# Scattering sorted token rows: two scatters in flight, and rows made six per tile around the gate product

## The chip, the cores and the metric

The kernel runs on one core of a Trainium2 chip. The metric is the device time of one execution in microseconds (us). Its engines work side by side, each through its own queue of instructions in order: TensorE (PE), VectorE (DVE), ScalarE (ACT), GpSimd (POOL) and SyncE (SP), which only issues transfers. They wait for each other on semaphores; a transfer raises its semaphore by 16 when it has landed.

## The reference

Four layers run over 2048 tokens of width 512. The change lies in the last, a mixture of experts with a shared expert:

```
xf = layernorm(x)                                   # 2048 x 512
top 2 of 8 experts per token, by softmax(xf @ gate_w) + expert_bias
token_idx = the 4096 (token, expert) pairs, sorted by expert
routed_in = xf[token_idx] * top_scores_sorted[:, None]
h = silu(ragged_dot(routed_in, w1, counts)) * ragged_dot(routed_in, w3, counts)
routed_out = ragged_dot(h, w2, counts)
out = silu(xf @ sw1) * (xf @ sw3) @ sw2             # the shared expert
out = out.at[token_idx].add(routed_out)
x = x + tanh(g_ffn[1]) * out
```

The two layers of attention type and the first feed-forward layer come before it and aren't touched.

## The kernel before

The last layer treats its work in tiles of 128 tokens. Tiles 0 to 15 are the shared expert's, over all tokens in their own order. Tiles 16 to 54 (39 of them) are the routed ones: rows of the tensor `xs1_sorted` in HBM, sorted by expert and each expert padded to whole tiles. The profile calls this tensor `xs_sorted`.

For a tile t TensorE does in turn: the transposes of tile t+1 ("turn"), the 24 matmuls of gate and up for tile t (`d_up`, called up here), the transposes of the gate product of t-1 (`d_mid`, "mid") and the 12 matmuls of the down projection of t-2 (`d_down`, "down"). ScalarE rounds the transposed tile (`dxh`), applies silu to the gate (`dsg`) and copies results out. VectorE makes the low part of the transposed tile (`dxl`), the gate product (`d_mul`, which writes `dmid`), and the low part of the transposed product (`d_hid`, which writes `dhl`). up(t) waits until the product of t-1 is made, and turn(t+1) until `dxl` of t is.

The router's choice is known in the middle of the shared expert, at tile `LATE` = 9. In tile 10 VectorE works out each token's two places in the sorted order (`places()`). From then on it also makes the sorted rows, between its other work: `rows(count)` makes the next `count` of 32 pieces, where piece n = 2t+k holds the normalized tokens of tile t times their score for their k-th choice (128 rows of 512 elements). There are eight buffers for pieces, and piece n waits until scatter n-8, the last reader of its buffer, has landed (`s_rsc[n % 8]`). GpSimd sends each piece to its places with an indirect transfer, 256 KB each; it waits only until the piece is made (`s_row`).

Per tile from 11 on VectorE makes four pieces ahead of the gate product and three behind it, so the last comes in tile 14. `results()` stands behind the pieces of tile 13 and works out which expert each routed tile has. SP stores the results of the shared tiles to HBM, and behind the store of tile 13 it waits for all 32 scatters and then loads the first two routed tiles (`load(TT)`, `xsd<-xs_sorted`). TensorE turns tile 16 ahead of down(15). Behind the scatters GpSimd has the casts of the next experts' weights (`w_all`), which begin once up(15) is through.

Of the kernel before, what the change touches and what calls it, by code (L numbers as in the profile page):

```python
# [46 lines left out]
LATE = 9  # L47
# [24 lines left out]
def program(nc, x, tok, ctx, g_xattn, g_ffn, su_ug, su_dp, wscale_ug, wscale_dp, w_up, w_gate, w_down,  # L72
            wkv_w, wkv_u, gate_w, w1, w2, w3, sw1, sw2, sw3, expert_bias, consts, out):
    es = ExitStack()
    with es:
        def sem(name):
            return es.enter_context(nc.semaphore(name))
# [268 lines left out]
        s_rsc = [sem(f"s_rsc{i}") for i in range(8)]  # L346
# [16 lines left out]
        def wait(eng, s, v):  # L363

            if not isinstance(v, int) or v > 0:
                eng.wait_ge(s, v)
# [149 lines left out]
        def _(pool):  # L516
# [169 lines left out]
            for b in range(1, NB):  # L686
# [6 lines left out]
                for c in range(DC):  # L693
                    n = DC * (b - 1) + c
# [48 lines left out]
            for t in range(TT):  # L743
                for k in range(2):
                    n = 2 * t + k
                    pool.wait_ge(s_row, n + 1)
                    pool.indirect_dma_start(xs1_dram, bass.IndirectOffsetOnAxis(ap=slw[:, k, t:t + 1], axis=0),
                                            rows_at[n % 8], None).then_inc(s_rsc[n % 8], 16)

# [698 lines left out]
        def _(dve):  # L1448
# [27 lines left out]
            n = E0 * TT  # L1476
# [53 lines left out]
            def statistics(q, signed=False):  # L1530
                for i in range(4 * q, 4 * q + 4):
                    last = dve.bn_stats(stats[:, i, :], xres[:, i, :])
                chain(last)
                deviations(q, signed)
# [115 lines left out]
            def norm(out_ap, in_ap, t, scale):  # L1650
                return dve.tensor_scalar(out_ap, in_ap, mv[:, t, 0:1], scale, ALU.subtract, ALU.mult)

            def front(n):

                decay = tab[:, T_DEC + n % DC:T_DEC + n % DC + 1]
                dve.wait_ge(s_ck, n + 1)
                chain(dve.tensor_tensor_scan(co[:, 1:513], decay.broadcast_to([P, 512]), bank[6][:, :], LOWEST, ALU.add, ALU.max))
                wait(dve, s_cl, 2 * n)
                wait(dve, s_cm, n)
                dve.scalar_tensor_tensor(out=cd[:, :], in0=bank[6][:, :], scalar=decay, in1=co[:, 0:512],  # L1660
                                         op0=ALU.subtract, op1=ALU.subtract).then_inc(s_cf, 1)

            def sums(n):
                e = ce[n % 2]
                dve.wait_ge(s_ce, 3 * n + 3)
                dve.wait_ge(s_cv, n + 1)

                wait(dve, s_cr, n if n <= NU - DC + 1 else n - 1)
                chain(dve.tensor_tensor(cev[:, :], bank[7][:, :], e[:, 1, :], ALU.mult))
                wait(dve, s_cna, n)  # L1670
                dve.tensor_tensor_scan(cp[:, 1:513], e[:, 0, :], cev[:, :], 0.0, ALU.mult, ALU.add)
                chain(dve.tensor_tensor_scan(cq[:, 1:513], e[:, 0, :], e[:, 1, :], 0.0, ALU.mult, ALU.add))
                wait(dve, s_cy, n)
                dve.tensor_tensor(cnum[:, :], bank[7][:, :], e[:, 2, :], ALU.mult).then_inc(s_cn, 1)
                chain(dve.tensor_tensor(e[:, 2, :], e[:, 2, :], cq[:, 0:512], ALU.add))

            def invert(n):
                e = ce[n % 2]
                dve.reciprocal(e[:, 2, :], e[:, 2, :]).then_inc(s_cd, 1)

            def add_out(n, bk):
                b, c = divmod(n, DC)
                dve.wait_ge(s_cr, n + 1)
                x_part = xres[:, 4 * b:4 * b + 4, c * P:(c + 1) * P]
                dve.scalar_tensor_tensor(out=x_part, in0=bank[bk][:, :].rearrange("p (i c) -> p i c", i=4), scalar=gates[:, 1:2],
                                         in1=x_part, op0=ALU.mult, op1=ALU.add).then_inc(s_co, 1)
# [16 lines left out]
            for g in range(NG):  # L1703
                b, k = divmod(g, NK)
                j, f = divmod(k, 2)
                n = DC * (b - 1)
# [50 lines left out]
            def d_x(t):  # L1757
                dve.wait_ge(s_dxh, t + 1)
                dve.tensor_tensor(dxl[t % 2][:, :, :].rearrange("p k n -> p (k n)"), bank[0][:, :],  # L1759
                                  f32(dxh[t % 2][:, :, :]).rearrange("p k n -> p (k n)"), ALU.subtract).then_inc(s_dxl, 1)  # L1760

            def d_mul(t):
                dve.wait_ge(s_dsg, t + 1)
                wait(dve, s_dmT, t - 1)
                if t < HELD:
                    dve.tensor_copy(lg[:, t, :], bank[2][:, HID:G_W]).then_inc(s_lg, 1)
                dve.tensor_tensor(dmid[t % 2][:, :], bank[3][:, 0:HID], dsg[:, :], ALU.mult).then_inc(s_dmid, 1)  # L1767

            def d_hid(t):
                dve.wait_ge(s_dhh, t + 1)  # L1770
                dve.tensor_tensor(dhl[t % 2][:, :, :].rearrange("p k n -> p (k n)"), bank[1][0:HP, :],
                                  f32(dhh[t % 2][:, :, :]).rearrange("p k n -> p (k n)"), ALU.subtract).then_inc(s_dhl, 1)
# [41 lines left out]
            def places():  # L1814
                dve.wait_ge(s_rank1, 1)
                n = E1 * TT
                chain(dve.tensor_copy(base1[:, :], bank[5][:, 0:n + E1]))
                rank = base1[:, 0:n].rearrange("p (e i) -> p i e", i=TT)
                chain(dve.tensor_tensor(cmp1[:, :, :], base1[:, n:n + E1].unsqueeze(2).broadcast_to([P, E1, TT]),
                                        cst[:, C_THR:C_THR + TT].unsqueeze(1).broadcast_to([P, E1, TT]), ALU.is_gt))  # L1820
                chain(dve.tensor_reduce(nt1[:, :], cmp1[:, :, :], AX.X, ALU.add))

                chain(dve.tensor_scalar(nt1[:, :], nt1[:, :], 1.0, None, ALU.max))
                chain(dve.tensor_tensor_scan(tend1[:, :], ones[:, 0:E1], nt1[:, :], 0.0, ALU.mult, ALU.add))
                chain(dve.tensor_tensor(tst1[:, :], tend1[:, :], nt1[:, :], ALU.subtract))
                chain(dve.tensor_scalar(tst1[:, :], tst1[:, :], float(P), None, ALU.mult))
                chain(dve.tensor_tensor(rank, rank, tst1[:, :].unsqueeze(1).broadcast_to([P, TT, E1]), ALU.add))
                for k in range(2):
                    chain(dve.tensor_tensor(tmp8[:, :, :], rank, sel[k][:, :, :], ALU.mult))
                    chain(dve.tensor_reduce(slf[:, k, :], tmp8[:, :, :], AX.X, ALU.add))  # L1830
                dve.tensor_copy(slw[:, :, :], slf[:, :, :]).then_inc(s_slot1, 1)
# [14 lines left out]
            def rows(count):  # L1846

                for n in range(rows_done[0], min(2 * TT, rows_done[0] + count)):
                    t, k = divmod(n, 2)
                    wait(dve, s_rsc[n % 8], 16 * (n // 8))  # L1850
                    norm(rows_at[n % 8], xres[:, t, :], t, rsc[:, k, t:t + 1]).then_inc(s_row, 1)
                rows_done[0] = min(2 * TT, rows_done[0] + count)
# [5 lines left out]
            for t in range(TT):  # L1858
                if HELD - 4 < t <= HELD:
                    r = t + 3  # L1860
                    dve.wait_ge(s_lp, r - HELD + 1)
                    dve.tensor_copy(lg[:, r, :], bank[5][:, (r - HELD) * E1:(r - HELD + 1) * E1]).then_inc(s_lr, 1)
                if t + 1 < TT:
                    d_x(t + 1)
                if t in VALUE_T:
                    sums(NU - DC + VALUE_T.index(t))
                if t > LATE + 1:
                    rows(4)
                d_mul(t)
                if t == LATE + 1:  # L1870
                    places()
                    rows(4)
                if t in KEY_T:
                    front(NU - DC + KEY_T.index(t))
                if t in BACK_T:
                    add_out(NU - DC + BACK_T.index(t), 5)
                if t == LATE - 1:
                    dve.wait_ge(s_co, NU)
                    statistics(NB - 1, True)
                if t >= 1:  # L1880
                    d_hid(t - 1)
                if t in VALUE_T:
                    invert(NU - DC + VALUE_T.index(t))
                if t == LATE:
                    scores()
                    choice()
                if t == LATE + 1:
                    rows(4)
                if t > LATE + 1:
                    rows(3)  # L1890
                if t == LATE + 4:
                    results()
            d_hid(TT - 1)
# [77 lines left out]
```

## Time and profile before

| | |
|---|---|
| median of 3 timed runs | 1345.48 us (1344.13 to 1347.64) |
| the profiled execution | 1356.95 us, its span 1355.3 us |
| TensorE busy | 1260.3 us, 93% of the span |
| VectorE, ScalarE, GpSimd busy | 654.7, 446.5 and 409.6 us |
| mean granted clock of TensorE | 0.971 of full speed |
| the 32 scatters (L747) | 34.9 us on GpSimd, mean 1091 ns |

The span goes from the first to the last instruction; 1.65 us lie around it. Times in the trace are counted from the span's start. An engine's "idle before" is the time that it stood still ahead of an instruction, with what released it. "Issue" means that nothing the profile shows held it; "remote" means that the releaser is another core or a queue that it doesn't know.

### The profile page before, as it was taken

The numbers are of one execution on the slowest core, as the hardware profiler recorded it, in microseconds if no ns is written. First come the engines' busy times: TensorE is split into PE (matmuls) and PEld (weight loads), VectorE is DVE, ScalarE is ACT, GpSimd is POOL, SyncE is SP. The second block draws the span as 40 slices with busy tenths as digits, with TensorE's granted clock in tenths as the row PEclk, the third lists the DMA queues.
The fourth block names the chain that finished last, engine by engine and source line by source line (L and its number), as shares of the span: only waits on it lengthen the run. The fifth ranks groups of instructions, "written<-read, shape, count | busy, mean of one in ns | idle before, by whom it ended". The sixth has DMA issues, their size and how long they took to land.

```text
span 1355.3 us, 18346 instructions
## 1 busy us (share of the span) xinstructions
PE 1260.3 (93%) x6226; PEld 1064.6 (79%) x6227; DVE 654.7 (48%) x1104; ACT 446.5 (33%) x755; POOL 409.6 (30%) x333
## 2 busy tenths in 40 slices
PE   5999989999999999999999979997999999999970
PEld 4788868888888888888888868886788888888860
DVE  6555356544356656565465466765232232223216
ACT  3333342233243523443343347550222222222210
POOL 2221112000022211321244142257656240017844
PEclk8999999999999999999999989998999999999985
DMA  6821367554649855885966231155445242224447
GB/s 199 273 86 56 102 217 287 186 196 175 225 182 347 302 221 194 331 306 194 273 251 221 68 89 39 33 183 202 170 136 186 78 159 74 74 76 154 141 155 256
DMA packets 88395, 240.42 MB, mean 177 GB/s; under 512 B 8300, under 2 KB 35144, under 8 KB 76040
## 3 DMA queue, kind: packets, MB, share of 16 engines
q1 hardware_dynamic: 64824, 160.19, 32.9%
q0 software_dynamic: 23040, 79.08, 18.1%
q8 instruction: 41, 0.67, 0.2%
q10 hardware_dynamic: 464, 0.27, 0.1%
q14 instruction: 26, 0.21, 0.0%
HBM read 163.75 MB, written 75.76 MB: 177 GB/s over the span
## 4 chain that ended last, share of the span: by engine, by line
PE 86%; DVE 4%; DMA 3%; issue 3%; ACT 1%; another core or an unknown queue 1%; POOL 1%; ACTq 0%; SPq 0%; DVEq 0%
PE bank L1160 26%; PE bank L1330 19%; PE bank L1188 12%; PE bank L1368 10%; PE bank L1085 4%; PE bank L1105 4%; PE bank L1115 2%; PE bank L1297 2%; PE bank L1348 1%; PE bank L1132 1%; DMA fin_high<-y_all,slr 1%; PE bank L1071 1%; DVE wl L1507 1%; POOL fin_high L777 1%
## 5 line engine op out<-in xcount | busy, mean ns | idle before, releaser
L1160 PE MATMUL bank<-xTh,G 128*128 128x512 f32 x1024 | 278.6, 397 | 1.8 <-DVE xTl L1613 1.8
L1330 PE MATMUL bank<-W,dxh 128*128 (+2 forms) x880 | 207.6, 378 | 23.8 <-DVE dmid L1767 11.5
L1160 PEld LDWEIGHTS bank<-xTh,G 128*128 128x128 f32 x1024 | 188.8, 188 | 42.6 <-issue 3.4
L1330 PEld LDWEIGHTS bank<-W,dxh 128*128 128x128 f32 x880 | 164.6, 192 | 40.4 <-issue 25.1
L1188 PE MATMUL bank<-DN,bhh 128*128 128x512 f32 x512 | 157.9, 390 | 0.0
L1160 PE MATMUL bank<-xTl,G 128*128 128x512 f32 x512 | 137.3, 390 | 0.0
L1368 PE MATMUL bank<-W,dhh 112*128 (+1 forms) x440 | 126.6, 410 | 5.4 <-issue 5.1
L1635 DVE SCALAR_TENSOR_TENSOR bs<-bank,tab,bs 128x512 f32<-128x512 f32 x64 | 47.5, 742 | 160.9 <-PE bank L1160 160.9
L1767 DVE TENSOR_TENSOR dmid<-bank,dsg 128x448 f32<-128x448 f32 x55 | 34.2, 622 | 177.8 <-ACT dsg L970 173.4
L1188 PEld LDWEIGHTS bank<-DN,bhh 128*128 128x128 f32 x512 | 96.2, 188 | 21.3 <-issue 1.7
L1160 PEld LDWEIGHTS bank<-xTl,G 128*128 128x128 f32 x512 | 96.1, 188 | 20.7
L1188 PE MATMUL bank<-DN,bhl 128*128 128x512 f32 x256 | 103.8, 405 | 0.0
L970 ACT ACTIVATE dsg<-bank 128x448 f32<-128x448 f32 x55 | 30.0, 545 | 220.9 <-PE bank L1330 213.2
L858 ACT ACTIVATE bhh<-bs 128x512 fp32r<-128x512 f32 x64 | 40.3, 629 | 185.3 <-DVE bs L1635 185.3
L1330 PE MATMUL bank<-W,dxl 128*128 (+2 forms) x440 | 100.9, 372 | 0.0
L1368 PEld LDWEIGHTS bank<-W,dhh 112*128 112x128 f32 x440 | 80.1, 192 | 21.7 <-issue 6.5
L1330 PEld LDWEIGHTS bank<-W,dxl 128*128 128x128 f32 x440 | 85.5, 194 | 7.3
L638 POOL TENSOR_TENSOR W<-wst,W 128x1792 fp32r<-128x1792 f32 (+1 forms) x21 | 89.7, 4271 | 0.7
L852 ACT ACTIVATE bs<-bank,tab 128x512 f32<-128x512 f32 x64 | 44.1, 689 | 136.2 <-PE bank L1160 136.2
L1759 DVE TENSOR_TENSOR dxl<-bank,dxh 128x512 fp32r<-128x512 f32 x55 | 37.8, 687 | 92.8 <-ACT dxh L952 92.8
L523 POOL TENSOR_TENSOR rstd<-vare,cst 128x4 f32<-128x4 f32 x12 | 12.4, 1032 | 228.5 <-DVE vare L1528 228.5
L980 ACT ACTIVATE dys<-bank 128x512 f32<-128x512 f32 x55 | 32.9, 598 | 130.0 <-PE bank L1368 102.7
(250 smaller groups left out, 1989.9 us busy)
## 6 DMA issues: line engine op xcount, KB each, us to landing
G<-gate_up_split SPq DMA_DIRECT2D x48, 1024.0 KB, 7.0
DN<-down_split SPq DMA_DIRECT2D x24, 1024.0 KB, 4.9
wst<-in_L_ffn_w POOLq DMA_DIRECT2D x24, 896.0 KB, 5.9
gate_up_split<-G SPq DMA_DIRECT2D x16, 1024.0 KB
y_all<-dys SPq DMA_DIRECT2D x55, 256.0 KB
xs_sorted<-zero POOLq DMA_DIRECT2D x3, 3328.0 KB, 20.8
xsd<-xs_sorted SPq DMA_DIRECT2D x39, 256.0 KB, 3.0
down_split<-DN SPq DMA_DIRECT2D x8, 1024.0 KB
```

What stands on the lines that cost most here:

```text
L638: pool.tensor_tensor(w_place(Wl, slot, p, width), w_rows(p, width), f32(w_place(Wh, slot, p, width)), ALU.subtract)\
L852: act.activation(bs[g % 2][:, :], bank[0][:, :], ACT.Silu, scale=tab[:, T_WGT + g % NK:T_WGT + g % NK + 1]).then_inc(s_bs, 1)
L858: act.activation(bhh[g % 2][:, :], bs[g % 2][:, :], ACT.Copy).then_inc(s_bhh, 1)
L1085: mm = pe.matmul(bank[2 + t % 2][:, :], a[t % 2][:, k, :], w[:, bass.ds(ex * DC + k, 1), :], start=(n == 0), stop=(n == 3 * DC - 1))
L1105: mm = pe.matmul(bank[4 + t % 2][:, :], a[t % 2][:, k, :], w[:, bass.ds(ey * DC + k, 1), :], start=(n == 0), stop=(n == 3 * DC - 1))
L1160: mm = pe.matmul(bank[m][:, :], G[:, c % 2, f, h, m, i, :], a[b % 2][:, i, :], start=(n == 0), stop=(n == 3 * DC - 1))
L1188: mm = pe.matmul(bank[2 + i][:, :], a[g % 2][:, i * P:(i + 1) * P], DN[:, c % 2, f, h, :], start=(k == 0 and n == 0), stop=(k == NK - 1 an ...
L1330: mm = pe.matmul(bank[o][:, 0:width], a[par][:, k, :], w[:, bass.ds(slot, 1), at + k * step:at + k * step + width].rearrange("p a n -> p ( ...
L1368: mm = pe.matmul(bank[4][:, :], a[par][:, k, :], w[0:HP, bass.ds(slot, 1), W_2 + k * D:W_2 + (k + 1) * D].rearrange("p a n -> p (a n)"), s ...
L1635: dve.scalar_tensor_tensor(out=bs[g % 2][:, :], in0=bank[1][:, :], scalar=tab[:, T_WUP + g % NK:T_WUP + g % NK + 1], in1=bs[g % 2][:, :], ...
L1759: dve.tensor_tensor(dxl[t % 2][:, :, :].rearrange("p k n -> p (k n)"), bank[0][:, :], f32(dxh[t % 2][:, :, :]).rearrange("p k n -> p (k n) ...
L1767: dve.tensor_tensor(dmid[t % 2][:, :], bank[3][:, 0:HID], dsg[:, :], ALU.mult).then_inc(s_dmid, 1)
```

## The change

GpSimd's scatter n waits, beside its piece, for the landing of scatter n-2. VectorE makes its pieces otherwise: in each of the tiles 11 to 14 it makes one piece ahead of the gate product, one directly behind it, and four at the tile's end (six per tile, before seven; the last comes in tile 14 as before). Tile 10 has 8 in both.

```
@@ gpsimd
                 for k in range(2):
                     n = 2 * t + k
                     pool.wait_ge(s_row, n + 1)
+                    if n >= 2:
+
+                        pool.wait_ge(s_rsc[(n - 2) % 8], 16 * ((n - 2) // 8 + 1))
                     pool.indirect_dma_start(xs1_dram, bass.IndirectOffsetOnAxis(ap=slw[:, k, t:t + 1], axis=0),
                                             rows_at[n % 8], None).then_inc(s_rsc[n % 8], 16)
@@ vector
                 if t > LATE + 1:
-                    rows(4)
+                    rows(1)
                 d_mul(t)
                 if t == LATE + 1:
                     places()
                     rows(4)
+                if t > LATE + 1:
+                    rows(1)
                 if t in KEY_T:
...
                 if t > LATE + 1:
-                    rows(3)
+                    rows(4)
```

VectorE's queue in tile 11 and the start of tile 12, before. L1651 makes a piece (`row`; `row_164`, `row_165`, `row_193` and `row_194` are the buffers of pieces 4 to 7), L1759 is `dxl`, L1767 the gate product, L1771 `dhl`:

```order
L1759 TENSOR_TENSOR dxl_159<-bank,dxh_158 128x512 [waits s_dxh]
L1651 TENSOR_SCALAR row<-xres,mv,rsc 128x512 [waits s_rsc0]
L1651 TENSOR_SCALAR row<-xres,mv,rsc 128x512 [waits s_rsc1]
L1651 TENSOR_SCALAR row<-xres,mv,rsc 128x512 [waits s_rsc2]
L1651 TENSOR_SCALAR row<-xres,mv,rsc 128x512 [waits s_rsc3]
L1767 TENSOR_TENSOR dmid_168<-bank,dsg 128x448 [waits s_dmT,s_dsg]
L1771 TENSOR_TENSOR dhl_171<-bank,dhh_169 112x512 [waits s_dhh]
L1651 TENSOR_SCALAR row_164<-xres,mv,rsc 128x512 [waits s_rsc4]
L1651 TENSOR_SCALAR row_165<-xres,mv,rsc 128x512 [waits s_rsc5]
L1651 TENSOR_SCALAR row_193<-xres,mv,rsc 128x512 [waits s_rsc6]
L1759 TENSOR_TENSOR dxl_161<-bank,dxh_160 128x512 [waits s_dxh]
```

The same place in the changed kernel, whose lines have moved by 3:

```order
L1762 TENSOR_TENSOR dxl_159<-bank,dxh_158 128x512 [waits s_dxh]
L1654 TENSOR_SCALAR row<-xres,mv,rsc 128x512 [waits s_rsc0]
L1770 TENSOR_TENSOR dmid_168<-bank,dsg 128x448 [waits s_dmT,s_dsg]
L1654 TENSOR_SCALAR row<-xres,mv,rsc 128x512 [waits s_rsc1]
L1774 TENSOR_TENSOR dhl_171<-bank,dhh_169 112x512 [waits s_dhh]
L1654 TENSOR_SCALAR row<-xres,mv,rsc 128x512 [waits s_rsc2]
L1654 TENSOR_SCALAR row<-xres,mv,rsc 128x512 [waits s_rsc3]
L1654 TENSOR_SCALAR row_164<-xres,mv,rsc 128x512 [waits s_rsc4]
L1654 TENSOR_SCALAR row_165<-xres,mv,rsc 128x512 [waits s_rsc5]
L1762 TENSOR_TENSOR dxl_161<-bank,dxh_160 128x512 [waits s_dxh]
```

The gate product has moved from behind four pieces (8 to 11) to behind one; piece 14 has moved from tile 11 into tile 12.

GpSimd's scatters of pieces 0 to 5 in the changed kernel:

```order
L750 DMA xs_sorted<-row,slw 4992x512 [waits s_row,s_slot1]
L750 DMA xs_sorted<-row,slw 4992x512 [waits s_row]
L750 DMA xs_sorted<-row,slw 4992x512 [waits s_rsc0,s_row]
L750 DMA xs_sorted<-row,slw 4992x512 [waits s_rsc1,s_row]
L750 DMA xs_sorted<-row_164,slw 4992x512 [waits s_rsc2,s_row]
L750 DMA xs_sorted<-row_165,slw 4992x512 [waits s_rsc3,s_row]
```

Before, all of them but the first wait for `s_row` alone; no scatter has changed its place.

## Rows read from the trace of the kernel before

**Rows 1.** Window: us; busy PE, PEld, DVE, ACT, POOL; granted clock; DMA share; GB/s.
```profile
910.00:920.00 10.00, 4.17 (x18) 3.35 (x18) 5.46 (x12) 1.93 (x4) 7.87 (x8) 0.87 0.54 204
```

**Rows 2.** Chain that ended last, in order: start us, us, what.
```profile
904.17 4.90 PE bank L1330 x24
...
912.30 0.44 PE bank L1297 x4
912.74 5.83 issue
918.57 7.70 PE bank L1330 x24
```

**Rows 3.** VectorE in time: start us, us, what, [idle before <-releaser].
```profile
910.99 0.59 DVE L1651 TENSOR_SCALAR row<-xres,mv,rsc 128x512 f32<-128x512 f32 x1
915.37 0.55 DVE L1651 TENSOR_SCALAR row<-xres,mv,rsc 128x512 f32<-128x512 f32 x1 [3.79 <-DMA xs_sorted<-row,slw]
...
917.82 0.60 DVE L1767 TENSOR_TENSOR dmid<-bank,dsg 128x448 f32<-128x448 f32 x1
...
918.95 1.44 DVE L1651 TENSOR_SCALAR row<-xres,mv,rsc 128x512 f32<-128x512 f32 x3
...
924.26 0.55 DVE L1651 TENSOR_SCALAR row<-xres,mv,rsc 128x512 f32<-128x512 f32 x1 [0.72 <-DMA xs_sorted<-row,slw]
...
943.77 0.17 DVE L1835 TENSOR_SCALAR slf<-slf 128x32 f32<-128x32 f32 x1
...
945.68 0.19 DVE L1842 CAST tex_i<-tex 128x48 int32<-128x48 f32 x1
...
952.12 1.45 DVE L1651 TENSOR_SCALAR row<-xres,mv,rsc 128x512 f32<-128x512 f32 x3
```

**Rows 4.** The scatters on GpSimd: all (ns min/median/max, starts), then single ones in time.
```profile
L747 POOL DMA_INDIRECT xs_sorted<-row,slw x32: 956/962/2453, 907.5 to 955.5; - x32
...
908.90 2.45 POOL L747 DMA_INDIRECT xs_sorted<-row,slw  x1 [0.30 <-issue]
911.66 0.96 POOL L747 DMA_INDIRECT xs_sorted<-row,slw  x1 [0.30 <-DVE row L1651]
...
919.24 1.98 POOL L747 DMA_INDIRECT xs_sorted<-row,slw  x1 [0.30 <-issue]
921.53 0.96 POOL L747 DMA_INDIRECT xs_sorted<-row,slw  x1 [0.30 <-DVE row L1651]
922.79 0.96 POOL L747 DMA_INDIRECT xs_sorted<-row,slw  x1 [0.30 <-issue]
...
947.07 0.96 POOL L747 DMA_INDIRECT xs_sorted<-row,slw  x1 [0.30 <-issue]
952.93 1.01 POOL L747 DMA_INDIRECT xs_sorted<-row,slw  x1 [4.90 <-DVE row L1651]
```

**Rows 5.** TensorE in time, tiles 13 and 14.
```profile
929.69 1.87 PE L1330 MATMUL bank<-W,dxh 128*128 128x448 f32 x8
...
934.66 0.60 PE L1348 MATMUL bank<-cst,dmid 128*112 128x128 f32 x4
...
940.38 2.56 PE L1330 MATMUL bank<-W,dxh 128*128 128x448 f32 x8 [1.89 <-DVE dmid L1767]
```

**Rows 6.** ScalarE in time, around the scatters and near the end.
```profile
939.03 0.54 ACT L970 ACTIVATE dsg<-bank 128x448 f32<-128x448 f32 x1 [7.63 <-remote]
...
950.39 0.60 ACT L980 ACTIVATE dys<-bank 128x512 f32<-128x512 f32 x1 [8.62 <-remote]
...
1322.12 0.60 ACT L980 ACTIVATE dys<-bank 128x512 f32<-128x512 f32 x1 [10.02 <-remote]
```

**Rows 7.** TensorE and SP's queue in time, tile 15 to the turn of tile 16.
```profile
955.54 1.79 PE L1330 MATMUL bank<-W,dxh 128*128 128x448 f32 x8
...
965.13 0.81 SPq L480 DMA_DIRECT2D xsd<-xs_sorted  x2
...
967.79 0.63 PE L1297 MATMUL bank<-cst,xsd 128*128 128x128 f32 x4
```

More of the change, by code:

```diff
@@ L746, in _ @@
                     pool.wait_ge(s_row, n + 1)
+                    if n >= 2:
+                        pool.wait_ge(s_rsc[(n - 2) % 8], 16 * ((n - 2) // 8 + 1))
                     pool.indirect_dma_start(xs1_dram, bass.IndirectOffsetOnAxis(ap=slw[:, k, t:t + 1], axis=0),
@@ L1867, in _ @@
                 if t > LATE + 1:
-                    rows(4)
+                    rows(1)
                 d_mul(t)
@@ L1872, in _ @@
                     rows(4)
+                if t > LATE + 1:
+                    rows(1)
                 if t in KEY_T:
@@ L1889, in _ @@
                 if t > LATE + 1:
-                    rows(3)
+                    rows(4)
                 if t == LATE + 4:
```

## The prediction

> **What bounds the kernel now.** I read the busy time first, then the 40 slices, then the chain that ended last: TensorE is busy for 93% of the span, so a change elsewhere counts only where TensorE stands idle. The change touches one stretch of some 50 us, from 907 to 956 us, in which the 32 scatters go out [rows 4]. There the windows show TensorE busy for 4.17 of 10 us [rows 1], and the chain shows why: a tile of the shared expert takes 8.57 us (904.17 to 912.74: 4.90 for up, the rest for mid, down and turn), but tile 12 starts only after 5.83 us of idle time and then takes 7.70 us for its up instead of 4.90 [rows 2]. The idle time ends with the 24 matmuls' wait for the gate product of tile 11. VectorE made that product at 917.82, because rows 8 to 11 stand ahead of it in its queue and each waits for the scatter that last used its buffer: row 8 went at 910.99, row 9 only at 915.37 [rows 3]. The granted clock of 910 to 920 is 0.87 [rows 1]: part of it was at the lower level (1.2 GHz) after the idle time, and this gives the 2.8 us above 4.90. So the queue of rows costs 8.6 us there.
>
> The scatters themselves start every 1.26 to 1.27 us (921.53, 922.79), except behind three long ones, of which the longest takes 2.45 us and the one at 919.24 takes 1.98 [rows 4]. VectorE is released 2.73 us after scatter 9 began (921.53 to 924.26) [rows 3, 4]: that is the time from issue to landing, as one engine sees it.
>
> A second loss stands in this stretch. TensorE begins the mid transposes of tile 13's stage at 934.66, so up(13) is through; ScalarE, which waits for just that, starts at 939.03, and its next copies of TensorE's results come as late as 950.39 [rows 5, 6]. The releaser is "remote", none that the trace knows. The same shows only once more, at 1322.12, within and behind the train of gathers at the end [rows 6]. Through it tile 14's up starts 1.89 us late [rows 5] and tile 15's not before 955.54 [rows 7].
>
> **Which frame.** The profiled execution took 1356.95 us, 11.5 us over the median of the timed ones (1345.48). Without the late signals the first stretch would run so: up(13) at 929.69 [rows 5], up(14) 8.6 later at 938.3, up(15), which has no turn ahead of it (0.44 less [rows 2]), at 946.5, its end 951.4, then mid, down, mid, down (6.5) to 957.9. Down(13) ends at 954.6 in this, its copy and store(13) follow, and the load of the first sorted tile behind them at about 955.8; it takes 2.66 us to its turn (965.13 to 967.79 [rows 7]): 958.5. The profile has 967.79, so the late signals cost 9.3 us here, and 10 us of wait at 1322.12 cost some more. The 11.5 us between profile and median are most easily these two; I take it that timed runs have little of them, and compute against 958.5. If they have them, that is a rival below.
>
> **The change, part by part.**
> *Rows.* 4 and 3 per tile become 1, 1 and 4. Tile 11's product now stands behind row 8 alone (its wait ended at 910.99): it is made at 911.6 to 912.2, and up(12) starts at 912.74 without idle time or lower clock. That gives back 5.83 + 2.8 = 8.6 us at this place. Most of it is taken again: rows 10 to 13 still stand ahead of dxl(13) and of tile 12's product.
> *The wait.* GpSimd may start scatter n only when n-2 has landed. What VectorE sees at 2.73 us, GpSimd turns into an issue a little later: the last row made it start at about 0.3 us after the row (952.12 plus a third of 1.45, to 952.93 [rows 3, 4]). I take 2.84 us per pair, 1.42 each. Bounds: 1.37 (2.73 for a pair, as quick as VectorE) and 1.50 (2.73 + 0.27). So the wait isn't free: 0.15 us per scatter over today's 1.27, because today's spacing already keeps just two in flight. Behind the waiting scatter on GpSimd stand only further scatters and then the weights of the second expert, whose casts have to wait for up(15) as well, today until 955.54 + 4.9 [rows 7].
> *A straggler counts twice.* Scatter 1 began at 908.90 and released row 9 at 915.37 [rows 3, 4], 6.5 us. Today scatters 2 to 8 go on meanwhile. Now scatter 3 can't start before 915.6 instead of 912.93 (1.27 after 911.66): 2.7 us.
> *Sum for the train.* Scatter 31 starts at 915.6 + 28 x 1.42 = 955.4, plus 1.0 each for the two later long ones [rows 4] = 957.4. It lands 2.7 later, at 960.1; SP's first load waits for all 32, and the turn comes at 960.1 + 2.66 = 962.8.
> *Sum for TensorE.* Row 13 waits for scatter 5: 915.6 + 2.84 + 2.73 = 921.2. With it, dxl(13), row 14 and the product, up(13) starts at 923.7 instead of 921.3. Six rows at 1.42 are 8.5 us, one tile; so up(14) is at 933.2, and with the 2.1 us of results() (943.77 to 945.68 + 0.19 today [rows 3]) ahead of tile 14's product up(15) is at 944.4. Mid, down, mid, down end at 956.1: 2 us earlier than 957.9. TensorE then stands idle until 962.8.
> *What is late next:* no longer a product but the landing of scatter 31. Against 958.5 that is +4.3 us. The idle time of 6.7 us is longer than the 5.83 us that ended in the lower clock [rows 2], so I add the same 2.8 us: +7.1. On the other side the long scatters: the one at 919.24 runs under three rows back to back (918.95, 1.44 us) [rows 3, 4], and the rows now come singly, each behind a landing. If both later ones shrink to 0.96 us, 2.0 us come off: +5.1. I take this, 1345.5 + 5.1 = 1350.6 us. From tile 16 on TensorE is the bound (39 tiles), so the shift stays until the end.
>
> The Trainium skill speaks of the price of a wait for landing. "DMA: Bandwidth & Descriptors", section "Anatomy of one DMA", gives a fixed 2.0 us, most of it the receipt of the write, plus bytes over 436 GB/s. By that an estimate for 256 KB is 2.6 us, 1.30 us each with two in flight; the train would be 3.4 us shorter than with 1.42 and the sum +1.7. The trace's 2.73 to the release decides for me. The same page's rules say to issue early and wait late, which is against this change.
>
> The page "SBUF — State Buffer", section "Who interferes with whom", says that VectorE's fast two-port modes (its tensor_scalar can be in one) lock GpSimd out while it writes descriptors. By that rule single rows make fewer long scatters, as the term of 2.0 us above has it from the rows; no row here shows the lock itself.
>
> **The rivals.**
> *A. The train as above, in timed runs without late signals:* +5.1, own range +1 (interval 1.37, no lower clock) to +9 (1.50, lower clock, long scatters kept). 1346.5 to 1354.5. Chance 0.58.
> *B. The wait costs nothing:* the landing of n-2 comes at 2.55 us, under GpSimd's own two issues, and the straggler is not there in a usual run. Then scatter 31 starts at about 950 and TensorE sets the end: 956.1 against 957.9, and no second idle time, -2 us: 1343.5. For it: two issues (2.53 us) and the landing (2.73) lie only 0.2 us apart. Against it: GpSimd's 0.3 us to wake, and row 9's wait of 3.8 us. It decides for "not slower" from an interval of 1.30 down, with scatter 3 at 913. Chance 0.17.
> *C. The late signals are in the timed runs too and stay:* TensorE's signals wait until the train stops. It stops when rows run out behind tile 14's product (row 26), 5 scatters remain, and the turn comes at about 968, as now (967.79): +0 to +3. Chance 0.12.
> *D. They are there, and scatters with pauses between them end them:* the side that is faster. TensorE reaches 956.1, the turn is at 962.8 instead of 967.79, less up to 2.8 us of lower clock given back: -2.2 to -5, and if the train is as quick as in B, -8: 1337.5 to 1343. For it: signals came back at 950.39, 2.4 us after the last scatter before the pause ended (947.07 + 0.96) [rows 4, 6]. It decides if the median of before holds more than some 4 us of them. Chance 0.13.
>
> **How the numbers follow.** A measurement of this kernel can tell about 0.3%, 4.0 us. Slower by more: two thirds or more of A and a little of C, 0.50. Within: the rest of A, B, most of C, a part of D, 0.37. Faster by more: the better part of D and the edge of B, 0.13. The likeliest single value is 1350.6. The range leaves out the lower two thirds of D and what lies above A: 1342.5 to 1355.
>
> **What would show it.** Right: scatters start about 1.42 us apart, scatter 3 right behind the landing of scatter 1, the last one starts at 955 to 958; up(12) follows at 912.7 without idle time; the turn of tile 16 waits for its load, with more than 4 us of TensorE idle ahead of it. Wrong: if the last scatter starts before 952 (B); if TensorE's turn at tile 16 doesn't wait for the load; if ScalarE's "remote" waits are gone and the median falls (D), or if they are as long as now in the profile while the timed runs differ from my +5 (then my frame was wrong).

## The result, and the profile after

| | before | changed |
|---|---|---|
| timed, median | 1344.81 us (1342.99 to 1347.64, 4 runs) | 1362.87 us (1360.84 to 1368.67, 4 runs) |
| ratio | | 1.0131, 95% interval 1.0112 to 1.0150 |
| the profiled execution | 1356.95 us, span 1355.3 | 1362.26 us, span 1360.6 |
| TensorE busy | 1260.3 us | 1258.0 us |
| first to last scatter | 907.5 to 955.5 | 909.1 to 966.6 |

The change makes the kernel 18 us slower (95% interval 15 to 20). The forecast was 1350.6 us with a range of 1342.5 to 1355: the direction was right, the time is outside the range. In the table the two spans lie only 5.3 us apart; the profile of before is the one with the late signals, and that is taken up with the last experiment but one.

The busy times of the changed kernel hardly moved, as busy times don't show a wait:

```profile
PE 1258.0 (92%) x6226; PEld 1062.6 (78%) x6227; DVE 655.8 (48%) x1104; ACT 446.3 (33%) x755; POOL 407.2 (30%) x333
```

The scatters as a group, with SP's first load of a sorted tile, and what GpSimd was idle for ahead of its scatters (us, times):

```profile
L480 SPq DMA_DIRECT2D xsd<-xs_sorted x39: 320/432/497, 969.5 to 1285.5; - x39
L750 POOL DMA_INDIRECT xs_sorted<-row,slw x32: 954/959/2452, 909.1 to 966.6; - x32
...
  DVE row L1654: 30.8, 23
  DMA xs_sorted<-row,slw: 5.0, 4
  issue: 2.4, 5
```

The row that answers to it in [rows 4] has 48.0 us from the first to the last start, of which one gap, behind the late signals, is 5.86 (947.07 to 952.93); a second profile of before, further down, has 42.9. Here it is 57.5. The usual scatter takes GpSimd as long as before (a median of 959 ns, before 962), and two of the long ones are gone, so what makes the train longer lies in the gaps. They are put down to VectorE's piece, 23 times. The scatters one by one show that this isn't the whole story:

```profile
910.51 2.45 POOL L750 DMA_INDIRECT xs_sorted<-row,slw  x1 [0.30 <-issue]
...
915.46 0.96 POOL L750 DMA_INDIRECT xs_sorted<-row,slw  x1 [1.23 <-DVE row L1654]
...
926.75 0.96 POOL L750 DMA_INDIRECT xs_sorted<-row,slw  x1 [0.54 <-DVE row L1654]
928.70 0.96 POOL L750 DMA_INDIRECT xs_sorted<-row,slw  x1 [0.99 <-DVE row L1654]
930.19 0.96 POOL L750 DMA_INDIRECT xs_sorted<-row,slw  x1 [0.53 <-DVE row L1654]
932.17 0.96 POOL L750 DMA_INDIRECT xs_sorted<-row,slw  x1 [1.01 <-DVE row L1654]
...
962.86 0.96 POOL L750 DMA_INDIRECT xs_sorted<-row,slw  x1 [0.57 <-issue]
...
966.63 0.96 POOL L750 DMA_INDIRECT xs_sorted<-row,slw  x1 [0.85 <-issue]
```

In this part of the train every second scatter starts 3.44 to 3.47 us after the other (926.75 to 930.19, 928.70 to 932.17): a pair in 3.45 us, 1.72 each. That is the usual pair and not the mean one: some landings come later, and from 915.46 to 966.63 a pair takes 3.65 us on average. The chain that ended last says what a pair is made of:

```profile
910.51 4.20 DMA xs_sorted<-row,slw
...
914.74 0.56 DVE row L1654
...
915.46 3.28 DMA xs_sorted<-row,slw
...
926.75 2.69 DMA xs_sorted<-row,slw
929.44 0.03 issue
929.47 0.56 DVE row L1654
930.03 0.16 issue
930.19 2.71 DMA xs_sorted<-row,slw
...
948.07 6.69 PE bank L1333 x24
...
961.81 10.30 issue
972.11 1.09 PE bank L1300 x4
...
977.89 4.91 PE bank L1333 x24
```

The scatters that set the usual pair land 2.69 to 2.71 us after their start (others in this chain take 2.97 to 4.20). Then come 0.75 us (929.44 to 930.19) until the scatter two places behind it starts. The chain draws VectorE's piece between them, but GpSimd doesn't need that piece: it fills the buffer that has just been read, and goes out six scatters later. VectorE waits for the same landing as GpSimd, and its piece happens to end just before the scatter starts. A releaser named in a profile is the event that came last, not always the one that was needed; the experiment with one scatter in flight settles this.

TensorE in time:

```profile
914.01 1.86 PE L1333 MATMUL bank<-W,dxh 128*128 128x448 f32 x8
...
925.76 3.33 PE L1333 MATMUL bank<-W,dxh 128*128 128x448 f32 x8 [1.44 <-DVE dmid L1770]
...
948.07 2.56 PE L1333 MATMUL bank<-W,dxh 128*128 128x448 f32 x8 [2.61 <-DVE dmid L1770]
...
972.11 1.09 PE L1300 MATMUL bank<-cst,xsd 128*128 128x128 f32 x4 [10.30 <-issue]
```

up(12) now follows at 914.01 with no idle time ahead of it, where before 5.83 us stood [rows 2]. The idle time has moved to the end of the stretch: 10.30 us ahead of the turn of tile 16, which waits for its load. The windows (columns as in [rows 1]), first the one that answers to [rows 1], then that idle time and what follows it:

```profile
910.00:920.00 10.00, 9.72 (x52) 8.52 (x52) 6.10 (x12) 3.75 (x7) 6.00 (x6) 1.00 0.38 142
961.81:972.11 10.30, 0.00 (x1) 0.04 (x1) 0.00 (x0) 0.60 (x1) 7.87 (x7) 0.71 0.43 144
972.11:982.00 9.89, 9.89 (x41) 8.62 (x42) 1.38 (x2) 1.68 (x3) 9.27 (x5) 0.79 0.61 211
```

From 910 to 920 TensorE is busy for 9.72 us instead of 4.17, at a granted clock of 1.00 instead of 0.87. So the stall that the profile of before showed is gone, and the kernel is slower all the same.

### The profile page after: what moved, and what is told of

Same layout as the page of the kernel before. It is cut to its first block, busy times and chain, and to the rows that moved or that the text cites. A ratio compares the mean times of both kernels' runs of the same rounds, so it can differ in the third digit from the quotient of the medians.

```text
span 1360.6 us, 18376 instructions
## 1 busy us (share of the span) xinstructions
PE 1258.0 (92%) x6226; PEld 1062.6 (78%) x6227; DVE 655.8 (48%) x1104; ACT 446.3 (33%) x755; POOL 407.2 (30%) x333
## 4 chain that ended last, share of the span: by engine, by line
PE 83%; DVE 6%; DMA 4%; issue 3%; POOL 2%; ACT 1%; POOLq 0%; ACTq 0%; DVEq 0%
PE bank L1163 26%; PE bank L1333 17%; PE bank L1191 12%; PE bank L1371 9%; PE bank L1088 4%; PE bank L1108 4%; DMA xs_sorted<-row,slw 2%; PE bank L1118 2%; PE bank L1300 2%; PE bank L1351 1%; PE bank L1135 1%; POOL fin_low L773 1%; DVE xres L1921 1%; DVE wl L1510 1%; PE bank L1074 1%
## 5 line engine op out<-in xcount | busy, mean ns | idle before, releaser
L1333 PE MATMUL bank<-W,dxh 128*128 (+2 forms) x880 | 207.3, 378 | 17.0 <-DVE dmid L1770 13.7
```

The costliest lines, as they stand in the source:

```text
L1333: mm = pe.matmul(bank[o][:, 0:width], a[par][:, k, :], w[:, bass.ds(slot, 1), at + k * step:at + k * step + width].rearrange("p a n -> p ( ...
```

## The experiments

Two theories stood at the start. *W*: the wait is the whole loss; each pair of scatters costs the time to its landing and the time from there to GpSimd's next start, and since the first load of a sorted tile waits for all 32, the length of the train comes through to the end. Its rival: the new order of the pieces delays the last ones, and the wait only shows it. Further rivals are in the expectations.

**The new order of the pieces alone.** The changed kernel without its edit on GpSimd:

```
-                    if n >= 2:
-
-                        pool.wait_ge(s_rsc[(n - 2) % 8], 16 * ((n - 2) // 8 + 1))
```

> The changed kernel without its new wait: pieces 1, 1 and 4 per tile, scatters as fast as their pieces come. Theory W (the wait for the landing is the whole loss: from the landing of n-2 to the start of n the profile after has 0.75 us, so 1.72 us per scatter instead of 1.27): the last scatter starts by about 951, tile 12's up follows without idle time, TensorE sets the end; the time is that of before or up to 6 us less, 1339 to 1346. Rival R (the order of the pieces is the loss: VectorE is held by pieces as often as before): slower than before by more than 5 us, 1350 or more.

Measured: 1345.53 us (10 runs), ratio to before 0.9992 (95% interval 0.9972 to 1.0012). The scatters, and the turn of tile 16:

```profile
L747 POOL DMA_INDIRECT xs_sorted<-row,slw x32: 956/961/2455, 908.5 to 950.3; - x32
```

```profile
955.84 1.08 PE L1297 MATMUL bank<-cst,xsd 128*128 128x128 f32 x4 [3.90 <-issue]
```

The train takes 41.8 us instead of 57.5. Without the wait nothing of the 18 us is left, and the order as such is worth nothing that can be measured, although it takes the stall at tile 12 away. The last scatter starts by 951 and up(12) follows without idle time, as expected; but it isn't TensorE that sets the end. It is through with the shared tiles at 951.94 and stands idle for 3.90 us, since the load waits for the train (last start 950.31, load 953.19, turn 955.84). So most of the gain goes into that idle time, and a part of the rest into the lower clock behind it: up(16) starts some 2 us earlier than in the second profile of before, less than the timed runs can tell from nothing.

**The wait alone.** The kernel before with those three lines.

> The kernel before with only the new wait: pieces 4 and 3 per tile. Theory W: the train of scatters lasts as long as in the changed kernel (some 57 us from first to last start), the turn of tile 16 waits for it, 1360 to 1366; and since four pieces stand ahead of each gate product, TensorE stalls in the tiles too, but inside the same train. Rival R: close to before, under 1350.

Measured: 1363.46 us (4 runs), ratio 1.0117 (1.0098 to 1.0137).

```profile
L750 POOL DMA_INDIRECT xs_sorted<-row,slw x32: 954/959/2454, 906.8 to 965.4; - x32
```

The train takes 58.6 us and the time is that of the changed kernel: the interval holds its 1.0131. Rival and W part here, and W stands. TensorE's idle time lies elsewhere than in the changed kernel (waits for the product of 5.15, 1.35, 4.31 and 2.25 us in the tiles, and only 3.52 ahead of the turn of tile 16), and yet the time is the same: it is the end of the train that sets it.

**Three in flight.** The changed kernel with

```
+                    if n >= 3:
+
+                        pool.wait_ge(s_rsc[(n - 3) % 8], 16 * ((n - 3) // 8 + 1))
```

> The changed kernel with the wait for n-3 in place of n-2. By theory W a scatter starts at best (2.7 + 0.75) / 3 = 1.15 us after the one before it by this wait, which is under the 1.27 us that two issues need: so the wait costs nothing and the time is that of the kernel with the new order of the pieces alone, within 0.3%. A rival, that the second wait itself costs (0.45 us more per scatter, whatever it waits for), gives 1.27 + 0.45 = 1.72 us per scatter again and 1360 us or more.

Measured: 1350.15 us (10 runs), ratio 1.0016 (0.9999 to 1.0032). Its scatters as a group, and some in time:

```profile
L750 POOL DMA_INDIRECT xs_sorted<-row,slw x32: 954/960/2452, 909.3 to 955.7; - x32
```

```profile
935.68 0.96 POOL L750 DMA_INDIRECT xs_sorted<-row,slw  x1 [0.30 <-issue]
936.94 0.96 POOL L750 DMA_INDIRECT xs_sorted<-row,slw  x1 [0.30 <-DVE row L1654]
940.02 0.95 POOL L750 DMA_INDIRECT xs_sorted<-row,slw  x1 [2.12 <-DMA xs_sorted<-row,slw]
```

Most start 1.27 us apart as before: three of them are 3.8 us, longer than the 3.45 us that a landing and the start behind it take, so the wait is over before GpSimd comes to it. Only a scatter that lands late holds it, as at 940.02 (3.08 us after the one before it; the scatter three places ahead took 4.68 us to land) and once early in the train (2.84 us, behind a landing of 4.63). These two pauses and one long scatter (2.26 us) make the train 46.4 us long instead of 41.8. The expectation that this wait costs nothing is missed by a little: 1350.15 us is 0.34% above the 1345.53 of the order alone. By the ratios to before, one more in flight takes 0.0115 of the 0.0131 away.

**A wait that never holds.** The same with n - 8, which has always landed.

> The changed kernel with the wait for n-8, which the piece n already needed for its buffer, so it never holds anything: what is measured is the second wait as an instruction. Theory W: under 0.1 us per scatter, the train as in the kernel with the order of the pieces alone, same time as that within 0.3%. Rival (the second wait itself costs 0.45 us per scatter): 32 times 0.45 = 14 us, near 1358.

Measured: 1346.51 us (10 runs), ratio 0.9991 (0.9977 to 1.0006).

```profile
L750 POOL DMA_INDIRECT xs_sorted<-row,slw x32: 956/960/2455, 907.7 to 949.2; - x32
```

The instruction costs nothing. What costs is being held.

**One in flight.** The same with n - 1. By W a scatter then starts every 3.45 us.

> The changed kernel with the wait for n-1: one scatter in flight. Theory W gives a spacing of 2.7 (issue to landing) + 0.75 (landing to the next issue) = 3.45 us, so 31 of them take 107 us in place of 57.5, and the time is 1363 + 50 = 1413 us. If landing gets much quicker with one alone, or if the 0.75 us belongs to two in flight, the spacing is 2.7 to 3.0 and the time 1390 to 1400.

Measured: 1416.71 us (2 runs), ratio 1.0529 (1.0502 to 1.0557); the train takes 110.8 us where 107 were expected. Scatters near the end of the train, and VectorE in the same time:

```profile
1001.33 0.96 POOL L750 DMA_INDIRECT xs_sorted<-row,slw  x1 [2.50 <-DMA xs_sorted<-row,slw]
1004.78 0.96 POOL L750 DMA_INDIRECT xs_sorted<-row,slw  x1 [2.50 <-DMA xs_sorted<-row,slw]
1008.24 0.96 POOL L750 DMA_INDIRECT xs_sorted<-row,slw  x1 [2.50 <-DMA xs_sorted<-row,slw]
```

```profile
1000.71 0.69 DVE L1774 TENSOR_TENSOR dhl<-bank,dhh 112x512 fp32r<-112x512 f32 x1 [1.88 <-ACT dhh L978]
1029.74 0.69 DVE L1762 TENSOR_TENSOR dxl<-bank,dxh 128x512 fp32r<-128x512 f32 x1 [28.34 <-ACT dxh L955]
```

3.45 and 3.46 us apart, in a stretch in which VectorE stands still and no piece is made any more. Further ahead, where pieces are still made, the spacing is the same (994.41 to 997.88, with the landing at 997.13). So the piece between landing and scatter was no part of the chain, and the 0.75 us pass on GpSimd's side.

**The two waits in the other order.** GpSimd waits first for the landing and then for the piece.

```
+                    if n >= 2:
+
+                        pool.wait_ge(s_rsc[(n - 2) % 8], 16 * ((n - 2) // 8 + 1))
                     pool.wait_ge(s_row, n + 1)
```

> The changed kernel with its two waits in the other order: first for the landing of n-2, then for the piece. Theory W1 (0.75 us pass because the landing is the wait nearest to the issue, behind which GpSimd still prepares it): the spacing falls toward 1.5 us and the time to some 1354 to 1357. Rival W2 (whatever the order, 0.75 us pass from a landing to an issue): same spacing of 1.72 us and 1363 us, within 0.3%.

Measured: 1356.83 us (4 runs), ratio 1.0089 (1.0063 to 1.0114).

```profile
926.72 1.14 POOL L750 DMA_INDIRECT xs_sorted<-row,slw  x1 [0.72 <-DMA xs_sorted<-row,slw]
928.25 1.14 POOL L750 DMA_INDIRECT xs_sorted<-row,slw  x1 [0.39 <-DMA xs_sorted<-row,slw]
929.88 1.14 POOL L750 DMA_INDIRECT xs_sorted<-row,slw  x1 [0.50 <-DMA xs_sorted<-row,slw]
```

```profile
929.64 0.55 DVE L1654 TENSOR_SCALAR row<-xres,mv,rsc 128x512 f32<-128x512 f32 x1 [1.09 <-DMA xs_sorted<-row,slw]
```

A pair takes 3.16 us (926.72 to 929.88), 0.29 less than in the changed kernel, and the releaser is now named as it is. The train is 53.3 us long instead of 57.5, and the time is the one that W1 expected. VectorE's row tells when the landing was: it starts 0.03 us behind it, so the scatter of 926.72 landed at 929.61, after 2.89 us, and GpSimd went on 0.27 us later. So of the 0.75 us some 0.48 depend on which wait stands last before the transfer. A part of this gain, 0.2 us, goes back: scatter and landing are slower by as much (1.14 us instead of 0.96, and 2.89 instead of 2.69). VectorE's piece now runs under the start of the scatter, and the last six scatters, behind the end of all pieces, take 0.96 us again; that the piece is what makes it slow is likely, but not tested. Why a wait for a landing costs more when it stands last isn't shown.

**The kernel before, once more.** No edit; it asks whether the late signals of the profile of before belong to the kernel.

> The kernel before, run once more for another profile. In the first profile ScalarE was released late by a releaser that the trace doesn't know. The prediction held that timed executions don't have this: then this profile has no such wait, a time within 0.3% of 1346, and the turn of tile 16 waits for its load, as with the order of the pieces alone. If the late signals belong to the kernel, they show again and the time is near 1357.

Measured: 1346.63 us (1 run), span 1345.0. It has no "remote" wait on ScalarE in this stretch or behind it. The scatters, and rows of its chain:

```profile
L747 POOL DMA_INDIRECT xs_sorted<-row,slw x32: 957/961/2453, 908.1 to 951.1; - x32
```

```profile
918.43 0.62 DVE dmid L1767
...
919.18 7.53 PE bank L1330 x24
...
959.24 0.63 PE bank L1297 x4
...
963.25 4.90 PE bank L1330 x24
```

The late product and the long up(12) are there as in [rows 2, 3]; the turn of tile 16 is at 959.24, where the working frame had 958.5 and the profile of before 967.79 [rows 7]. The late signals were of that one execution. One part of the expectation is missed: the turn doesn't wait for its load as with the order of the pieces alone. TensorE's own work ends at 959.01, and it stands idle for 0.22 us only; train and load have some room here. In the profiles of all the other kernels here the turn starts 5.48 to 5.58 us behind the start of the last scatter; here it is 8.2. Between this profile and that of the changed kernel the spans differ by 15.6 us, which lies in the timed interval of 15 to 20.

**Down(15) ahead of the turn of tile 16,** on top of the new order of the pieces. If TensorE has to stand idle for the load, it may as well have its work done first.

```
+            d_down(TT - 1, 1, True)
             ...
-            d_down(TT - 1, 1, True)
```

> The changed order of the pieces without the new wait, and with down(15) ahead of the turn of tile 16 on TensorE. With the order of the pieces alone TensorE stands idle for 3.9 us ahead of that turn, until the last scatter has landed and is loaded, and then runs at the lower clock for a part of down(15) and what follows. If the end of the train is what sets the time, the turn comes no earlier and down(15) (2.8 us) is taken from behind it: 2.5 to 4.5 us less than with the order of the pieces alone, 0.2 to 0.35% faster than the kernel before. If TensorE's own work sets it, no change.

Measured: 1345.69 us (12 runs), ratio 1.0003 (0.9989 to 1.0017). The two turns ahead of up(16):

```profile
956.78 0.60 PE L1297 MATMUL bank<-cst,xsd 128*128 128x128 f32 x4
958.89 0.63 PE L1297 MATMUL bank<-cst,xsd 128*128 128x128 f32 x4 [1.51 <-DVE dxl L1759]
```

The idle time ahead of the first turn is gone, but a new wait of 1.51 us for `dxl` stands between the turns, which down(15) had covered. The forecast gain of 0.2 to 0.35% is missed: the interval ends at 0.11% faster. No version here is faster than the kernel before by more than the noise.

## Why the prediction was wrong

Times of the changed kernel are given with 1.6 us taken off where they are set beside the forecast, since its first scatter starts that much later (909.1 against 907.5).

*The stall at tile 12:* right. up(12) follows without idle time at the full clock (914.01, so 912.4 against 912.74). *The straggler counts twice:* right in kind, too large in size. Scatter 3 starts at 915.46, right behind the landing of scatter 1, but that took 4.20 us here and not 6.5: 913.9 against the forecast's 915.6.

*"I take 2.84 us per pair, 1.42 each":* **this is the step that failed.** A pair takes 3.45 us, 1.72 each, outside even the upper bound of 1.50. The 2.73 us to the landing were right for the usual scatter (2.69 to 2.75), though some take longer. Wrong was what I put on top of them: 0.11 us, at most 0.27, taken from how VectorE reacts and from one row in which GpSimd was held for a piece. From a landing that it is held for, GpSimd needs 0.75 us as the change has its waits. With the wait for the piece in the last place it needs 0.27 us, just the figure of my upper bound: the row that I took it from was a wait for a piece. The bound was no bound, because no row showed GpSimd held by a wait for a landing.

The sum from there: 28 scatters behind scatter 3 take 51.17 us (915.46 to 966.63), against 41.8 forecast (28 x 1.42 and two long ones). 28 x (1.72 - 1.42) are 8.4, pairs longer than 3.45 us, up to 4.07, make about 3 (one is 962.86 to 966.63), and the two long ones aren't there, -2.0. With scatter 3 itself 1.7 earlier the last scatter starts at 965.0 instead of 957.4. Taking the two long scatters off again, as the sum did, the train ends 9.6 us later than forecast. With that alone the sum would have been 1350.6 + 9.6 = 1360.2, within 2.7 us of the median. With the lower clock as measured (below) it is 1359.2. Against the two profiles this fits: their spans differ by 15.6 us, 1.0 of it ahead of the first scatter (909.1 and 908.1), and the sum gives 13.7. Of the 18 us of the timed runs some 4 have no term here.

*What is late next:* right in kind. The turn comes 5.48 us behind the start of the last scatter (966.63 to 972.11), forecast 5.4 (2.7 and 2.66), and waits for its load. The idle time is 10.3 us instead of 6.7.

*TensorE's own end:* 961.81, so 960.2 against 956.1. My own terms don't add up to that 956.1: 923.7 and the 8.5 us of six rows are 932.2 and not 933.2, and with 8.5 and 2.1 more up(15) is at 942.8 and not 944.4. It changes nothing, since the train ends later. In the run up(13) starts nearly as forecast (925.76, so 924.2 against 923.7). What came on top is the lower clock, in up(13) and in up(15) (6.69 us, 948.07 in the chain), and the slower pieces, for which up(15) waits 2.61 us. The window of the changed kernel from the turn ahead of up(13) on (TensorE's busy time, granted clock, DMA share, GB/s):

```profile
923.69:932.00 8.31, 6.87 (x21) 0.59 0.49 184
```

At 0.59 a part of it ran at the lower level (1.2 GHz), behind waits of 1.33 us for `dxl` and 1.44 us for `dmid`, and up(13) with 24 matmuls takes 7.77 us (925.76 to 933.53) instead of 4.90. It is hidden, since the train ends later still.

*The lower clock at the turn, 2.8 us:* too much. From the turn of tile 16 to the end of the turn of tile 17 the changed kernel takes 5.78 us (972.11 to 977.89 in its chain), with a clock of 0.79 in the window from there, the kernel before 4.01 us (959.24 to 963.25 in its second profile): 1.8 us.

*The long scatters:* right. Of the three long ones (two of some 2 us and one of 2.45) one is left, at 910.51, which runs under four pieces back to back. The order of the pieces alone and the wait alone each have the same one left; three in flight has one of 2.26 us besides, so single pieces don't always keep it away. *The frame:* right, as the second profile of before shows; rivals C and D rested on the late signals and fell with them. *Rival B* needed an interval of 1.30 or less, and fell.

The Trainium skill, "DMA: Bandwidth & Descriptors", section "Anatomy of one DMA", gives by its formula the 2.6 us for a landing that I had as an estimate; the trace has 2.69 to 2.75 for the usual scatter and agrees to within 0.15 us. It is the time to the landing, and the interval of 1.30 that I drew from it fell. The same page's rule, under "Rules for kernel authors", to issue early and wait late fits the runs with eight, three, two and one in flight: 0.9991, 1.0016, 1.0131 and 1.0529 of the time before, of which the first two can't be told from 1.

On the long scatters the rule of the Trainium skill, "SBUF — State Buffer", section "Who interferes with whom", foretold the right direction: fewer of them with single pieces. No run here shows the lock itself.

## What to carry to other kernels

In these runs a train of transfers with k in flight went, at best, at the larger of the issuing engine's own interval (here 1.27 us) and the time from start to landing plus the engine's time from landing to its next start, over k (here 3.45 us over k); landings that come late make it longer. Cost a new wait by a row in which *that* engine waits for *that* kind of event, and where there is none, give the range an upper end that is as far as the engine's other gaps go. Where an engine has two waits ahead of a transfer, try both orders: here the wait for the landing in the first place gave back 6 of the 18 us. And ask what waits for the last of the train: a stall in the middle can be taken away for nothing when the load behind the train sets the end.

## What the runs showed of the hardware

- GpSimd starts an indirect transfer 0.75 us after the landing that it was held for when that wait stands last (929.44 to 930.19), and 0.27 us after it when the wait for the piece stands last (929.61 to 929.88). After a piece that it was held for it is about 0.3 us (the row at 952.93 of [rows 4]). VectorE starts 0.03 us after the same landing (929.44 to 929.47).
- A wait that is already over costs nothing (41.5 us for the train with it, 41.8 without).
- TensorE's granted clock was 0.59 from 923.69 to 932.00, where two waits (1.33 us for `dxl` and 1.44 us for `dmid`) stand ahead of up(13). The matmuls behind them took 2.9 us more than at the full clock, as much again as the waits.
- In one execution of before, waits of ScalarE of up to 10 us ended by a releaser that the trace doesn't know, and it was 11 us longer than the median; none of the other nine profiles has such a wait. The cause stays open.
